# Best indices in PSUM behind the logits, no logit copy, and new engine orders, in a metaformer layer on eight cores

### What is the reference?

```python
# x: (32, 64, 64, 128)
x = x + linear_attention(ln(x))        # q softmax over 32 channels, k softmax over 4096 tokens, output layer norm
t = x.reshape(32, 4096, 128)
h = ln(t)
probs = softmax(h @ router_w + router_b)             # 8 experts
top_p, top_i = jax.lax.top_k(probs, 2)
top_p = top_p / sum(top_p)
expert_out = einsum('bnd,edc->bnec', h, expert_w) + expert_b
t = t + einsum('bnk,bnkc->bnc', top_p, take_along_axis(expert_out, top_i[..., None], axis=2))
```

### What was edited?

The indices of the best experts are written to PSUM, in bank t1 behind the logits, and not to SBUF. MAX8 and the index search read the logits in t1; the VectorE copy of the logits to SBUF is removed. The one-hot comparison reads the indices from t1, so TensorE's next use of t1 waits for the comparison (oh) and not for the copy. The comparison's slot moves from 13 to 12. The orders of all phases on all engines are new; of these the one of the main phase is shown.

```diff
@@ -43,8 +43,8 @@
 LAG = dict(
     st1=0, xn1=1, x1t=1, hi1=1, lo1=1, q=8, kt=1, qmax=8, qsub=8, qexp=9, qsum=9, qr=9, qn=10, qt=10, qtc=10,
     kmax=1, bound=1, kexp=2, shrink=2, ket=2, ke=2, ctx=2, csum=2, rk=2, cn=2, cturn=2, cnt=2, cv=2, cm=2, mixp=3, mix=3,
-    o=10, st3=10, x2=11, st2=11, xn2=12, x2t=12, hi2=12, lo2=12, rout=12, logit=12, top=12,
-    topi=12, gap=12, oh=13, e2=12, e2p=13, r2=13, gb=13, gc=13, gate=13, experts=14, weigh=14, prod=14, prod3=14,
+    o=10, st3=10, x2=11, st2=11, xn2=12, x2t=12, hi2=12, lo2=12, rout=12, top=12,
+    topi=12, gap=12, oh=12, e2=12, e2p=13, r2=13, gb=13, gc=13, gate=13, experts=14, weigh=14, prod=14, prod3=14,
     sum3=15, pairs=15, ysum=15, y=15, store=16, finish=14,
 )
...
@@ -55,58 +55,58 @@
...
     "main": dict(
-        pe=("experts.0.0 experts.0.1 x1t experts.1.0 q qt mixp experts.1.1 ket experts.2.0 x2t ctx o prepare experts.2.1 "
-            "cturn rout kt cv experts.3.0 experts.3.1"),
-        act=("hi1 kexp e2p prod.0 qtc ke qexp hi2 shrink prod.1 cn cnt prod.2 rlog prepare nmean rexp prod3 prod.3 e2"),
-        pool=("xn1 qn xn2 pairs ysum prepare sum3 gb gc y gate gap"),
-        dve=("x2.0 x2.1 x2.2 finish.0 x2.3 weigh.0.0 weigh.0.1 st2.0 weigh.0.2 lo1 weigh.0.3 weigh.1.0 weigh.1.1 mix "
-            "finish.1 qmax st1.0 qsub weigh.1.2 oh weigh.1.3 qsum weigh.2.0 lo2 weigh.2.1 csum weigh.2.2 rk prepare st1.1 "
-            "weigh.2.3 weigh.3.0 r2 qr st2.1 st3.0 logit weigh.3.1 st3.1 weigh.3.2 weigh.3.3 top kmax topi bound cm"),
+        pe=("prepare qt experts.0.0 x1t experts.0.1 experts.1.0 q x2t mixp experts.1.1 experts.2.0 ket o rout ctx "
+            "experts.2.1 kt cturn experts.3.0 cv experts.3.1"),
+        act=("e2p hi1 qtc prod.0 kexp hi2 shrink qexp ke prod.1 rlog nmean cn prepare rexp cnt e2 prod.2 prod3 prod.3"),
+        pool=("qn xn1 xn2 pairs gb ysum sum3 gc prepare y gate gap"),
+        dve=("finish.0 x2.0 x2.1 x2.2 x2.3 st1.0 weigh.0.0 st1.1 weigh.0.1 st2.0 weigh.0.2 lo1 weigh.0.3 weigh.1.0 qmax "
+            "weigh.1.1 mix r2 qsub weigh.1.2 lo2 weigh.1.3 weigh.2.0 qsum st2.1 st3.0 top finish.1 st3.1 qr prepare "
+            "weigh.2.1 csum weigh.2.2 rk topi weigh.2.3 weigh.3.0 kmax weigh.3.1 oh weigh.3.2 bound weigh.3.3 cm"),
     ),
...
@@ -166,7 +166,7 @@
         cn, cnt, cm, mix = sb("cn", [P, P]), sb("cnt", [P, P]), sb("cm", [P, P]), sb("mix", [P, 2, 2 * P])
         x2, xn2 = sb("x2", [P, X2, T * P]), sb("xn2", [P, 2, T * P])
         x2h, x2l = sb("x2h", [P, 4, T * P], F16), sb("x2l", [P, 4, T * P], F16)
-        logit, top, top_i = sb("logit", [P, 2, T, E]), sb("top", [P, 2, T, 8]), sb("top_i", [P, 2, T, 8], U32)
+        top = sb("top", [P, 2, T, 8])
         gap, e2, e2p = (sb(n, [P, 2, T]) for n in ("gap", "e2", "e2p"))
         r2, oh12 = sb("r2", [P, 2, T]), sb("oh12", [P, 2, T, 2, E])
         gate = sb("gate", [P, 2, T, E])
@@ -183,6 +183,8 @@
         pk = ps("pk", [P, 512])
         px = ps("px", [P, 3 * 512])
         ctx_ps = t0[:, 0:P + 1]
+        logit = t1[:, 0:T * E].rearrange("p (t e) -> p t e", t=T)
+        top_i = t1[:, T * E:2 * T * E].bitcast(U32).rearrange("p (t e) -> p t e", t=T)
         q_ps = pq[:, 0:T * P].rearrange("p (t c) -> p t c", t=T)
 
 
@@ -202,7 +204,7 @@
             folded emaxed eturned etop ediag eall escaled eraw ehigh esplit centred
             st1 st2 st3 lnv rs nmean xn1 x1t hi1 lo1 q qmax qsub qexp qsum qr
             kt kmax bound shrink kexp ket ke ctx csum rk cn cturn cnt cv cm mixp mix
-            qn qt qtc o x2 xn2 x2t hi2 lo2 rout logit top gap topi oh e2 e2p r2 gb gc gate
+            qn qt qtc o x2 xn2 x2t hi2 lo2 rout top gap topi oh e2 e2p r2 gb gc gate
             expv exps acc prod prod3 pairs ysum sum3 y""".split()
         S = {n: sem("s_" + n) for n in names}
         xa_in = [sem(f"s_xa_in{r}") for r in range(4)]
@@ -410,7 +412,7 @@
             def route(m):
                 pe.wait_ge(S["hi2"], m + 1)
                 pe.wait_ge(S["lo2"], m + 1)
-                take("t1", (S["logit"], m + 1))
+                take("t1", (S["oh"], m + 1))
                 for t in range(T):
                     hi, lo, to = x2h[:, m % 4, tile_of(t)], x2l[:, m % 4, tile_of(t)], t1[:, t * E:(t + 1) * E]
                     mm(to, hi, wr_h[:, :], start=True, stop=False)
@@ -917,32 +919,25 @@
                 dve.wait_ge(S["hi2"], m + 1)
                 v.tensor_tensor(x2l[0:P - 1, m % 4, :], t1[0:P - 1, :], x2h[0:P - 1, m % 4, :], ALU.subtract).then_inc(S["lo2"], 1)
 
-            def gates_logit(m):
+            def gates_top(m):
                 dve.wait_ge(S["rout"], m + 1)
-                at_least(dve, S["topi"], m - 1)
-                v.tensor_copy(logit[:, m % 2, :, :], t1[:, 0:T * E].rearrange("p (t e) -> p t e", t=T)).then_inc(S["logit"], 1)
-
-            def gates_top(m):
-                dve.wait_ge(S["logit"], m + 1)
                 at_least(dve, S["topi"], m - 1)
                 at_least(dve, S["gap"], m - 1)
                 for t in range(T):
-                    last = v.max(top[:, m % 2, t, :], logit[:, m % 2, t, :])
+                    last = v.max(top[:, m % 2, t, :], logit[:, t, :])
                 last.then_inc(S["top"], 1)
 
             def gates_index(m):
-                r = m % 2
                 dve.wait_ge(S["top"], m + 1)
-                at_least(dve, S["oh"], m - 1)
                 for t in range(T):
-                    last = v.max_index(top_i[:, r, t, :], top[:, r, t, :], logit[:, r, t, :])
+                    last = v.max_index(top_i[:, t, :], top[:, m % 2, t, :], logit[:, t, :])
                 last.then_inc(S["topi"], 1)
 
             def gates_onehot(m):
                 dve.wait_ge(S["topi"], m + 1)
                 at_least(dve, S["gate"], m - 1)
                 v.tensor_tensor(oh12[:, m % 2, :, :, :], expert_no[:, :, :].rearrange("p (t k) e -> p t k e", t=T),
-                                top_i[:, m % 2, :, 0:2].unsqueeze(3).to_broadcast([P, T, 2, E]), ALU.is_equal).then_inc(S["oh"], 1)
+                                top_i[:, :, 0:2].unsqueeze(3).to_broadcast([P, T, 2, E]), ALU.is_equal).then_inc(S["oh"], 1)
 
             def gates_first(m):
```

More of the change, by code:

```diff
@@ L57 @@
     "boot": dict(
[L58 to L64, removed]
+        pe=("experts.0.0 q x1t experts.0.1 o experts.1.0 mixp experts.1.1 qt experts.2.0 kt ket rout cv experts.2.1 "
+            "experts.3.0 cturn x2t ctx prepare experts.3.1"),
@@ new lines @@
+        act=("prod3 hi1 kexp hi2 shrink qtc rlog e2 nmean prod.0 e2p prod.1 rexp prod.2 cnt prod.3 qexp prepare cn ke"),
+        pool=("ysum xn2 gc prepare gap gate qn sum3 gb pairs y xn1"),
+        dve=("weigh.0.0 qmax qsum x2.0 cm topi lo2 st1.0 weigh.0.1 top x2.1 st1.1 weigh.0.2 weigh.0.3 weigh.1.0 weigh.1.1 "
+            "st2.0 weigh.1.2 qr weigh.1.3 st3.0 weigh.2.0 lo1 st2.1 weigh.2.1 qsub finish.0 prepare oh weigh.2.2 r2 "
+            "finish.1 rk x2.2 st3.1 weigh.2.3 kmax weigh.3.0 mix csum x2.3 bound weigh.3.1 weigh.3.2 weigh.3.3"),
@@ L65 @@
     ),
     "fill": dict(
[L67 to L73, removed]
+        pe=("prepare cturn q mixp experts.0.0 x1t experts.0.1 experts.1.0 ket cv kt experts.1.1 experts.2.0 rout o "
+            "experts.2.1 experts.3.0 ctx qt experts.3.1 x2t"),
@@ new lines @@
+        act=("e2p kexp prod.0 prod3 prod.1 hi1 rlog prepare qexp qtc nmean e2 shrink prod.2 rexp cnt prod.3 hi2 cn ke"),
+        pool=("pairs qn ysum xn1 gc gap y sum3 prepare gb xn2 gate"),
+        dve=("st1.0 qsum x2.0 weigh.0.0 weigh.0.1 st1.1 rk st2.0 qmax lo1 top qsub st3.0 prepare x2.1 mix weigh.0.2 "
+            "weigh.0.3 weigh.1.0 weigh.1.1 weigh.1.2 st2.1 weigh.1.3 st3.1 kmax cm weigh.2.0 oh x2.2 weigh.2.1 weigh.2.2 "
+            "r2 x2.3 lo2 bound weigh.2.3 weigh.3.0 csum finish.0 weigh.3.1 topi finish.1 qr weigh.3.2 weigh.3.3"),
@@ L74 @@
     ),
     "ramp": dict(
[L76 to L82, removed]
+        pe=("experts.0.0 qt prepare q x1t experts.0.1 x2t mixp experts.1.0 ket experts.1.1 experts.2.0 o experts.2.1 rout "
+            "ctx experts.3.0 kt cturn cv experts.3.1"),
@@ new lines @@
+        act=("qexp prod.0 prod.1 prod.2 kexp qtc shrink hi1 hi2 e2p ke prepare rlog nmean rexp cn prod3 prod.3 cnt e2"),
+        pool=("qn pairs gc xn1 ysum y prepare gb xn2 gate sum3 gap"),
+        dve=("weigh.0.0 x2.0 finish.0 x2.1 weigh.0.1 x2.2 x2.3 qsum qmax weigh.0.2 st1.0 finish.1 lo1 qr weigh.0.3 st2.0 "
+            "weigh.1.0 lo2 st2.1 weigh.1.1 weigh.1.2 weigh.1.3 mix st1.1 st3.0 weigh.2.0 top prepare st3.1 qsub topi "
+            "weigh.2.1 weigh.2.2 weigh.2.3 weigh.3.0 r2 weigh.3.1 csum rk kmax oh bound cm weigh.3.2 weigh.3.3"),
@@ L92 @@
     ),
     "drain": dict(
[L94 to L100, removed]
+        pe=("experts.0.0 mixp qt x1t experts.0.1 experts.1.0 ket q x2t kt experts.1.1 ctx experts.2.0 o cturn experts.2.1 "
+            "experts.3.0 rout experts.3.1 cv prepare"),
@@ new lines @@
```

(14 more changed lines are left out.)

### What did one profiled run look like?

One profiled execution on the slowest core, in us unless ns is written; L12 is line 12 of the kernel. 1 busy time (PEld: TensorE's weight loads), 2 busy tenths in 40 slices (PEclk: granted clock), 3 DMA queues, 4 the chain that ended last, 5 costly groups with the idle time before them and its releaser, 6 DMA issues.

```text
span 469.6 us, 11055 instructions; the slowest of 8 cores (465.3 to 469.6 us)
## 1 busy us (share of the span) xinstructions
PE 402.8 (86%) x2714; PEld 260.3 (55%) x2714; DVE 420.9 (90%) x1562; ACT 334.7 (71%) x1064; POOL 358.8 (76%) x553
## 2 busy tenths in 40 slices
PE   6667678789999998999989999999999999988683
PEld 5445556666555655666656655555565555544321
DVE  2367769779999999999999999999989999999997
ACT  2366745458878778877879877777888776786763
POOL 6524724447888888889988888888979888786874
PEclk9589989789999999999999999999999999999998
DMA  5422101000111111100111111100000000010001
GB/s 140 102 73 58 53 18 45 22 1 1 47 47 47 45 47 47 45 28 22 45 47 47 45 47 47 45 25 24 24 24 25 23 24 22 29 43 24 24 26 64
DMA packets 12658, 18.93 MB, mean 40 GB/s; under 512 B 1459, under 2 KB 4531, under 8 KB 12596
## 3 DMA queue, kind: packets, MB, share of 16 engines
q1 hardware_dynamic: 12164, 18.04, 12.4%
q10 hardware_dynamic: 432, 0.20, 0.2%
HBM read 9.84 MB, written 8.39 MB: 39 GB/s over the span
## 4 chain that ended last, share of the span: by engine, by line
DVE 37%; PE 26%; issue 22%; ACT 10%; POOL 2%; DMA 1%; DVEq 1%; ACTq 1%; POOLq 0%
DVE acc L964 16%; PE t L319 6%; DVE st L805 5%; PE px L440 4%; ACT prod L572 3%; PE px L442 3%; PE px L441 3%; ACT x1h L471 3%; PE t L365 2%; DVE qmax L843 2%; DVE qsum L857 2%; DVE qe L849 2%; PE pq L402 2%; POOL xn L644 2%; DVE x L831 2%
## 5 line engine op out<-in xcount | busy, mean ns | idle before, releaser
L561 ACT ACTIVATE prod<-px,gate 128x128 f32<-128x128 f32 x512 | 146.2, 376 | 52.4 <-PE px L442 52.2
L440 PE MATMUL px<-we_h,x2h 128*128 128x512 f16 x256 | 97.1, 379 | 32.8 <-ACT prod L572 18.0
L964 DVE SCALAR_TENSOR_TENSOR acc<-px,gate,acc 128x128 f32<-128x128 f32 x324 | 110.0, 339 | 2.6
L442 PE MATMUL px<-we_h,x2l 128*128 128x512 f16 x256 | 97.4, 381 | 0.0
L441 PE MATMUL px<-we_l,x2h 128*128 128x512 f16 x256 | 97.2, 380 | 0.0
L696 POOL TENSOR_TENSOR prod<-prod 128x1280 f32<-128x1280 f32 (+1 forms) x31 | 84.0, 2710 | 1.7 <-ACT prod L561 1.7
L644 POOL TENSOR_SCALAR xn<-xa,nmean,rs 128x128 f32<-128x128 f32 x128 | 55.8, 451 | 36.3 <-ACT rs L521 36.3
L440 PEld LDWEIGHTS px<-we_h,x2h 128*128 128x128 f16 x256 | 24.9, 97 | 69.6 <-issue 54.9
L661 POOL TENSOR_SCALAR xn<-x,nmean,rs 128x128 f32<-128x128 f32 x128 | 55.7, 449 | 3.8 <-ACT rs L521 3.4
L402 PE MATMUL pq<-mix,qt 128*128 128x256 f32 x224 | 53.4, 381 | 0.0
L319 PE MATMUL t<-ident,xn 128*128 128x128 f32 x256 | 42.3, 290 | 8.5 <-POOL xn L644 5.9
(11 more groups left out here) (144 smaller groups left out, 962.8 us busy)
## 6 DMA issues: line engine op xcount, KB each, us to landing
xa<-in_x SPq DMA_DIRECT2D x32, 256.0 KB, 2.8
out<-acc SPq DMA_DIRECT2D x31, 256.0 KB, 2.1
prod<-in_L_ffn_expert_w SPq DMA_DIRECT2D x2, 512.0 KB, 8.5
out<-acc SPq DMA_DIRECT2D x2, 128.0 KB, 1.7
wq<-in_L_conv_w_qkv ACTq DMA_DIRECT2D x3, 64.0 KB, 4.2
wo<-in_L_conv_w_out SPq DMA_DIRECT2D x1, 64.0 KB, 9.2
bo<-in_L_conv_b_out SPq DMA_DIRECT2D x1, 64.0 KB, 8.9
ln_s<-in_L_conv_ln_scale SPq DMA_DIRECT2D x1, 64.0 KB, 9.7
```

Of the source, the lines that this page charges most:

```text
L440: mm(bank, hi, we_h[:, w], start=True, stop=False)
L442: mm(bank, lo, we_h[:, w], start=False, stop=True).then_inc(S["exps" if half else "expv"], 1)
L561: last = af(prod[:, m % 2, e, tile_of(t)], unit_bank(m, 2 * t + 1)[:, e * P:(e + 1) * P], ACT.Copy, scale=gate[:, m % 2, t, HALF + e:HALF ...
L964: v.scalar_tensor_tensor(out=a, in0=unit_bank(m, 2 * t)[:, e * P:(e + 1) * P], scalar=gate[:, m % 2, t, e:e + 1], in1=x2[:, m % X2, tile_o ...
```

### How long did it take before?

| | before |
|---|---|
| median of the timed runs | 470.14 us (469.98 to 471.57) |
| profiled execution | 471.29 us |
| span of its slowest core | 469.6 us (all cores 465.3 to 469.6) |
| VectorE busy | 420.9 us, 90% |
| TensorE matmul busy | 402.8 us, 86% |
| GpSimd busy | 358.8 us, 76% |
| ScalarE busy | 334.7 us, 71% |

### What happened to the run time?

The changed kernel takes 442.06 us (median of 4 runs, 441.31 to 442.50), the kernel before on the same chip 470.86 us.

What follows compares the result with a forecast made beforehand. VectorE was taken to bound the steady part, TensorE and GpSimd close behind. 17.4 + 5.5 - 6 gave 17 us off VectorE, up to 23; a bit over half of 23, 13 us, was to reach the end: 457 us, range 447 to 468.

Steps and rivals of the forecast that it cites:

- VectorE bounds the steady part: Steady part: VectorE is the bound, busy 38.93 of 40 us, closely followed by TensorE at 36.94 and GpSimd at 35.58.
- The comparison is held up by GpSimd: One-hot comparison on VectorE: with both operands in SBUF, a GpSimd tensor_tensor of 2.91 us holds it up; 822 ns mean.
- The operand in PSUM removes that wait, 17.4 us: One-hot comparison: with indices in PSUM it costs at most 278 ns, not 822, saving 17.4 us over 32.
- a risk for the bank: Logit bank in PSUM: a comparison late in VectorE's new order could make TensorE wait about 0.6 us per slot.
- 16 ns more for each of 384 small reads of PSUM, 6 us: MAX8 and index search on VectorE: reading PSUM adds 16 ns to each of 384 small instructions, about 6 us.
- A bit over half of 23 us reaches the end, 13 us: Whole kernel: with TensorE and GpSimd near their limits, 13 us of VectorE's saving shortens the time, giving 457 us.
- the upper 23: VectorE: the most the change takes off it, 23 us, if the PSUM reads are free.
- the 17 that the prediction's own sum took off VectorE: VectorE: 17.4 us from the comparison plus 5.5 from the logit copy, less 6 for PSUM reads, 17 us.
- in the bad case they lose a little: Slower case, 474 us: bank waits cost 19 us against 17 saved, new orders lose slightly; slower by over 0.5%: 0.08.
- TensorE would wait for the bank now held until the comparison, 0.6 us a slot in the bad case: Logit bank, shared with two transposes per slot: TensorE waits about 0.6 us in each of 32 slots, 19 us.

### Why the prediction missed the time

The main cause of the gain is that a small VectorE instruction, the one-hot comparison, no longer waits for GpSimd's pair sums of 2.91 us, and that VectorE's sequence was what set the period. Two kernels that differ in nothing but where the comparison stands in a slot, both with its two operands in SBUF, show it: among the pair sums it took 1.17 us and the kernel 463.35 us, among the short normalisations 0.21 us and 445.91 us. Moved alone in the kernel before, it brought 11.1 us. The kernel with the comparison among the pair sums, which has the new orders and no logit copy, was only 9.7 us faster than the kernel before (463.35 against 473.01 us).

The usual period of the main phase, step by step, each on top of the one before, gives the shares:

| kernel | period, us | step |
|---|---|---|
| before | 12.77 | |
| comparison moved to the end of slot 12 | 12.04 | 0.73 |
| all other new orders | 11.61 | 0.43 |
| logit copy removed, logits read in PSUM, their bank held until the comparison | 11.42 | 0.19 |
| indices in PSUM too | 11.37 | 0.05 |

Other sequences of steps share it out in another way: with the old orders, the missing copy and the logits and indices in PSUM brought only 0.09 (12.04 to 11.95), not 0.24.

**VectorE bounds the steady part: right for the kernel before.** It was busy 38.93 of 40 us, and what was taken off the comparison came back in the period: 0.96 us (1.17 - 0.21) against 1.03 with the new orders, 0.77 us against 0.73 with those of before. In the changed kernel TensorE idles even less than VectorE (busy 39.87 and 39.58 of 40 us); which of them sets its period was not tried.

**The comparison is held up by GpSimd: right.** It took 822 ns in the mean and 1.02 us in most periods of the main phase, ending 0.07 to 0.09 us after the GpSimd pair sums in which it started; after the change it takes 218 ns. The Trainium skill, page SBUF — State Buffer, section "Who interferes with whom", says that a VectorE instruction with two SBUF inputs contends with a GpSimd instruction that reads SBUF; it calls the shared pair of ports an exclusive lock, where the order of issue decides which of the two blocks. The trace agrees for the pair sums, with the 0.07 to 0.09 us above.

**The operand in PSUM removes that wait, 17.4 us: the size was nearly right, the credit was wrong.** The duration fell by 19.3 us in all. But with the indices put back in SBUF and the rest of the change kept, the kernel took 444.00 us with a comparison of 246 ns. The new orders had already moved it to GpSimd instructions of 0.43 us each. The prediction spoke of the comparison's late place in the new order only as a risk for the bank, and did not ask what GpSimd does at the new time.

**16 ns more for each of 384 small reads of PSUM, 6 us: the size came out, by luck.** The index search went from 155 to 180 ns, MAX8 from 148 to 161, the match load from 69 to 81, 128 of each: 128 x 50 ns = 6.4 us. But reading the logits in PSUM is not where it comes from. In the new orders with all these operands in SBUF the three took 162, 156 and 75 ns; with the logits read in PSUM 163, 156 and 72; with the indices in PSUM too 180, 161 and 81. So 4.0 us (128 x 31 ns) came with the indices' move and 2.7 us with the new orders. The 16 ns were no price of PSUM either: they set statistics of 412 ns from PSUM against others of 396 from SBUF, and a third group of the same profile takes 418 ns from SBUF:

```profile
L805 DVE BATCH_NORM_STATS2 st<-xa 128x6 f32<-128x256 f32 x64 | 25.9, 418 | 1.1 <-DMA xa<-in_x 1.1
```

The kernel without the copy, with the logits in PSUM, was 6.2 us faster than the one with it (444.00 against 450.17 us).

**A bit over half of 23 us reaches the end, 13 us, because TensorE at 92% and GpSimd were near their limits: this step failed.** No row stood behind the half, and 13 is half of the upper 23 but three quarters of the 17 that the prediction's own sum took off VectorE. With the new orders, 17.3 us taken off the comparison (24.5 to 7.2 us in all) shortened the kernel by 17.4 us (463.35 to 445.91), although TensorE was busy 37.34 of 40 us in the slower of the two. Moved in the kernel before, the comparison lost 16.0 us (26.3 to 10.3) and the kernel 11.1; there nearly all of it reached the usual period of the main phase (0.73 of 0.77 us), and little came of the rest behind it, where the moved comparison waits for another GpSimd instruction. TensorE was no barrier: a rough estimate from its busy share alone, 470 x 36.94 / 40 = 434 us, leaves 36 us. Even that share is no firm floor. Over six periods of the main phase TensorE was busy 11.79 us of each before and 11.54 us after, and the mean period after, 11.56 us, is shorter than the 11.79.

**The new orders had no term in the sum, and in the bad case they lose a little: this step failed, and it is the larger part.** On the old data they alone gave 450.17 us, 21.4 us less than before; some 11 of these are the comparison's new place, the other 10 or so are the rest. As a rough sum, 18.4 us off VectorE (19.3 + 5.5 - 6.4) and these 10 come close to the 28.8 us measured; the prediction took 13 of the first and nothing of the second. What in the moved steps brought the 10 us stays open. TensorE's wait for ScalarE to free an expert bank is one sign: between 140 and 300 us it was 10.7 us before and 4.3 us with only the comparison moved, and in the kernels with the new orders it is not among the listed waits. But it is not listed either in the one of them that took 463.35 us, with the comparison among the pair sums; there TensorE waits 10.5 us for VectorE instead. So a wait that went need not have been the cost.

**TensorE would wait for the bank now held until the comparison, 0.6 us a slot in the bad case: it hardly does.** The whole trace after has 4 such waits of its matmuls, 3.8 us in all, and none between 100 and 320 us. In one period of the main phase the comparison ends at 222.33 us and TensorE's transposes of q, which need the bank next, start at 222.50 without idle time ahead of them.

### What carries over to other kernels?

A short instruction with a long duration should be read against what the neighbour engine runs at that moment: if its end always follows the neighbour's end by the same 0.08 us, moving it by a few places in the order may be worth as much as moving its operand to another memory. When a change moves both data and order, price the order too, by looking up what runs beside each moved step. A busy share of 92 or 93% on the second engine is no reason to halve a saving: here that engine let the 17.4 us of the comparison through whole.

### What did the runs show of the hardware?

Not every GpSimd instruction costs VectorE the same. The comparison with both operands in SBUF took 1.17 us when it started 1.83 us into a tensor_tensor of 2.91 us, but 0.21 to 0.25 us when it ran beside a group of four tensor_scalar of about 0.43 us each. In four kernels it then started, in most periods, close to the boundary between two of the four or to the start of the first (0.04, 0.42, 0.87 and 0.89 us into the group), and the group took 1.77 to 1.87 us, where it takes 1.73 us beside the comparison that reads PSUM. Whether short waits ahead of its recorded start are hidden there, or the group simply gives way between two instructions, the traces don't show. The index's move to PSUM shortened the period by 0.05 us although the index searches of a period got about 0.12 us longer (4 x 31 ns); so such waits could hold up to about 0.17 us a period, which is an estimate.

With the same new orders the small instructions took no longer on logits in PSUM than on logits in SBUF (index search 163 against 162 ns, MAX8 156 and 156), but the search took 180 ns with its result in PSUM as well.
